# Self-attention of a fused decoder: queries and values padded by the load, values product ahead of the turns, norm work behind the shift, filler matmuls in the first waits

## What was changed

The host lays out queries and values with their zeros and ones in place, and DMA brings them as they are used: 2.10 MB of queries that were not loaded before, and 2.36 MB of values where there were 1.05 MB. The clearing passes and copies on GpSimd and VectorE go. The token load moves up behind the second quad. In the loop of both attentions the values product of tile i-2 is issued ahead of the turn of tile i-1. The norm work of VectorE comes after the subtraction and the division. Filler matmuls (mask shape, into bank 7) stand before the first scores (8), after the first (2) and after the second (8) in self-attention, and after the second (6) in cross-attention.

```diff
+            def keep_streaming(n):
+                for _ in range(n):
+                    nc.tensor.matmul(bank[:, 7, :], ident_bf[:, :], mask_bf[:, 0, None, :].to_broadcast([P, 8, S]),
+                                     start=True, stop=True)
...
+            keep_streaming(fill[0])
             for i in range(n + 2):
                 if i < n:
                     scores(i)
                 if after_first and i == 0:
                     after_first()
+                if i < 2:
+                    keep_streaming(fill[1 + i])
                 if beside and i == n:
                     beside(0)
-                if 1 <= i <= n:
-                    turn(i - 1)
                 if beside and i == n + 1:
                     beside(1)
                 if i >= 2:
                     weigh(i - 2)
+                if 1 <= i <= n:
+                    turn(i - 1)
...
-                if also:
-                    also(i if i is not None else j + 3)
                 if i is not None:
                     link.wait(have_m)
...
                     nc.vector.tensor_tensor(work[:, j].rearrange("p (h d) -> p h d", d=HD), o_view(j)[:, :, 0:HD],
                                             r[:, :, None].to_broadcast([P, H, HD]), ALU.mult).then_inc(s["taken"], 1)
+                if also:
+                    also(i if i is not None else j + 3)
...
-                sp.dma_start(v_rows[:, 512 * q:512 * (q + 1)], io["v_self"][:, 512 * q:512 * (q + 1)]).then_inc(s_quad_in[q], 16)
-            sp.dma_start(x_tok[:, :, :], io["x"]).then_inc(s_x, 16)
+                sp.dma_start(q_diag[:, 4 * q:4 * q + 4], io["q_self"][:, 4 * q:4 * q + 4]).then_inc(s_q_in[q], 16)
+                sp.dma_start(v_pair[:, 8 * q:8 * q + 8], io["v_self"][:, 8 * q:8 * q + 8]).then_inc(s_quad_in[q], 16)
+                if q == 1:
+                    sp.dma_start(x_tok[:, :, :], io["x"]).then_inc(s_x, 16)
...
-            nc.gpsimd.memset(v_pair[:, :, :, :], 0.0).then_inc(s_v_clear, 1)
-            pool.wait_ge(s_v_clear, 1)
-            for h in (0, 1):
-                nc.gpsimd.memset(v_pair[64 * h:64 * h + 64, :, :, h * (HD + 1) + HD], 1.0).then_inc(s_v_clear, 1)
-                pool.wait_ge(s_v_clear, 2 + h)
...
-                   lambda i: pe.wait_ge(s_built, 2 * (i // 4) + 1), lambda i: pe.wait_ge(s_built, 2 * (i // 4) + 2),
-                   turn_first)
+                   lambda i: pe.wait_ge(s_q_in[i // 4], 16), lambda i: pe.wait_ge(s_quad_in[i // 4], 16),
+                   turn_first, fill=(8, 2, 8))
...
-                   after_first=lambda: queries(NQ - 1))
+                   after_first=lambda: queries(NQ - 1), fill=(0, 0, 6))
...
-            link(nc.vector.memset(q_diag[:, :, :, :], 0.0))
-            dve.wait_ge(s_v_clear, 3)
-
-            def build_quad(q):
-                dve.wait_ge(s_k_in[q], 16)
-                for rg, b in RG_B:
-                    last = cp(own_q(rg, b, 4 * q, 4), k_comp[rows_of(rg, b), 4 * q:4 * q + 4])
-                last.then_inc(s_built, 1)
-                dve.wait_ge(s_quad_in[q], 16)
-                for h in (0, 1):
-                    r = slice(64 * h, 64 * h + 64)
-                    last = cp(v_pair[r, 8 * q:8 * q + 8, :, h * (HD + 1):h * (HD + 1) + HD],
-                              v_rows[r, 512 * q:512 * (q + 1)].rearrange("p (b a e) -> p b a e", a=H // 2, e=HD))
-                last.then_inc(s_built, 1)
...
             def norm1(i):
-                if i % 4 == 1 and i // 4 + 1 < NQ:
-                    build_quad(i // 4 + 1)
...
-            build_quad(0)
```

More of the change, by code:

```diff
@@ L156, in build @@
         hT = sb("hT", [2, FC, 512])
-        v_rows = hT[:, 1].rearrange("p f n -> p (f n)")
         hT_flat = hT[:, :, :, :].rearrange("p a f n -> p (a f n)")
@@ L261, in build @@
         s_quad_in = [sem(f"quad_in{q}") for q in range(NQ)]
-        s_built, s_v_clear = sem("s_built"), sem("s_v_clear")
+        s_q_in = [sem(f"queries_in{q}") for q in range(NQ)]
         s_w = sem("s_w")
@@ L354, in att_spread, with att_pe @@
                     after(i)
-        def att_pe(pe, s, n, mask_lhs, mask_of, seed, have_q=None, have_v=None, beside=None, after_first=None):
+        def att_pe(pe, s, n, mask_lhs, mask_of, seed, have_q=None, have_v=None, beside=None, after_first=None, fill=(0, 0, 0)):
+            def keep_streaming(n):
+                for _ in range(n):
+                    nc.tensor.matmul(bank[:, 7, :], ident_bf[:, :], mask_bf[:, 0, None, :].to_broadcast([P, 8, S]),
+                                     start=True, stop=True)
             def put_mask(bk):
@@ L1728, in lay_out @@
     a["k_self"] = xr.reshape(P, NT, 2, S)
-    a["v_self"] = x.reshape(B, S, H // 2, 2, HD).transpose(3, 1, 0, 2, 4).reshape(P, B * (H // 2) * HD)
+    k = a["k_self"].reshape(2, 2, 32, NT, 2, S)
+    q = np.zeros((2, 2, 32, NT, 2, 2, S), np.float32)
+    for b in (0, 1):
+        q[:, b, :, :, :, b] = k[:, b]
+    a["q_self"] = q.reshape(P, NT, 2, P)
+    v = np.zeros((2, S, B, H // 2, 2, HD + 1), np.float32)
+    for h in (0, 1):
+        v[h, :, :, :, h, 0:HD] = x.reshape(B, S, H // 2, 2, HD)[:, :, :, h].transpose(1, 0, 2, 3)
+        v[h, :, :, :, h, HD] = 1.0
+    a["v_self"] = v.reshape(P, B, H // 2, VW)
     a["ctxT"] = c.reshape(T, D).T
```

## The program it belongs to

```python
def _L0_attn_ref(src, ...):
    q = k = v = src.reshape(B, S, 16, 8)                 # no projections
    scores = q . k, -1e9 where |q_pos - k_pos| > 32
    attn = softmax(scores) @ v
    x = _layernorm(src + attn, ln1_g, ln1_b)
    ff = maximum(x @ W1 + b1, 0) @ W2 + b2
    return _layernorm(x + ff, ln2_g, ln2_b)
x = _layernorm(x + _L0_attn_ref(x, ...))
x = _layernorm(x + _L0_xattn_ref(x, ctx_1024, ...))      # 16 heads, window of 16, causal
```

## Baseline

| what | before |
|---|---|
| device time, median of 3 (lowest to highest) | 535.43 us (526.42 to 540.83) |
| the profiled execution: its time, its span | 526.4 us, 524.5 us |
| mean granted TensorE clock | 0.827 |
| busy: TensorE matmul, VectorE, ScalarE, GpSimd | 71%, 59%, 36%, 36% of the span |
| TensorE work on one tile at the full clock: mask, scores, turn, values | 0.54 + 1.09 + 1.09 + 1.04 us |
| cross-attention loop, two tiles in the middle (subtraction at 186.21 to the one at 193.99) | 7.78 us |
| value copies of a quad (L1271), two of 0.42 us and the step between | 0.86 us |
| loads and stores of the first 60 us | 15.03 MB, 333 to 470 GB/s from 9 to 40 us |

### Profiler output for the unedited kernel

How to read it: one execution, slowest core, us unless ns; L and a number is a source line. 1 busy time by engine, 2 the same in 40 slices (tenths; PEclk the granted TensorE clock), 3 DMA queues, 4 the chain that set the end, 5 groups by cost and what they waited for, 6 DMA issues and landing times.

```text
span 524.5 us, 8125 instructions
## 1 busy us (share of the span) xinstructions
PE 369.9 (71%) x3089; PEld 269.6 (51%) x3089; DVE 308.9 (59%) x958; ACT 188.9 (36%) x312; POOL 187.0 (36%) x213
## 2 busy tenths in 40 slices
PE   1688797899559899974139848881565457887682
PEld 0465566566326667763125625661454446874552
DVE  6777787877747877695920000012788788755315
ACT  0334435344574555521024314220635333041322
POOL 5231232713325222030665666752542211620003
PEclk9998999799978999995558979987677755697677
DMA  8992000000000000020011111114200000000002
GB/s 277 422 382 66 1 1 1 2 2 1 1 1 1 1 1 3 2 61 21 0 40 41 44 43 40 56 35 129 58 1 1 0 2 0 2 0 0 1 0 81
DMA packets 17718, 23.88 MB, mean 46 GB/s; under 512 B 2320, under 2 KB 13712, under 8 KB 17040
## 3 DMA queue, kind: packets, MB, share of 16 engines
q1 hardware_dynamic: 15632, 19.16, 10.5%
q0 software_dynamic: 2048, 4.20, 2.8%
HBM read 17.06 MB, written 6.29 MB: 45 GB/s over the span
## 4 chain that ended last, share of the span: by engine, by line
PE 45%; DVE 25%; ACT 12%; issue 7%; POOL 5%; another core or an unknown queue 3%; DMA 2%; SPq 0%; DVEq 0%; POOLq 0%; ACTq 0%
PE bank L883 5%; PE bank L380 4%; PE bank L403 4%; DVE probs L479 4%; PE bank L390 4%; PE bank L890 4%; ACT probs L438 4%; PE bank L781 3%; PE bank L791 3%; PE bank L361 3%; DVE neg_max L450 3%; ACT q_diag L1119 3%; PE bank L759 2%; PE bank L539 2%
## 5 line engine op out<-in xcount | busy, mean ns | idle before, releaser
L351 POOL TENSOR_TENSOR scratch<-k_comp,con 128x512 f32<-128x512 f32 x32 | 33.6, 1051 | 91.9 <-PE bank L380 91.8
L450 DVE TENSOR_REDUCE neg_max<-bank 128x16 f32<-128x1024 f32 x34 | 41.6, 1223 | 39.4 <-PE bank L380 39.3
L390 PE MATMUL bank<-con,probs 128*128 128x128 f32 x272 | 38.9, 288 | 23.7 <-ACT probs L438 23.6
L523 POOL TENSOR_SCALAR var_e<-mv 128x4 f32<-128x4 f32 x32 | 8.5, 265 | 128.8 <-DVE mv L1504 56.6
L438 ACT ACTIVATE probs<-probs 128x1024 f32<-128x1024 f32 x34 | 35.9, 1056 | 45.6 <-DVE probs L479 45.6
L427 ACT COPY probsT<-bank 128x1024 f32<-128x1024 f32 x34 | 34.4, 1012 | 47.8 <-PE bank L390 47.8
L1484 DVE TENSOR_TENSOR probsT<-bank,mb 128x512 f32<-128x512 f32 x7 | 4.8, 692 | 76.1 <-remote 42.9
L390 PEld LDWEIGHTS bank<-con,probs 128*128 128x128 f32 x272 | 30.6, 146 | 36.9 <-ACT probs L438 34.3
L539 PE MATMUL bank<-con,x_tok 128*128 128x128 f32 x80 | 20.9, 365 | 34.9 <-DVE x_tok L501 19.3
L883 PE MATMUL bank<-probs,mw 128*128 128x512 f32 x64 | 34.1, 682 | 12.2 <-ACT probs L1159 9.0
L380 PE MATMUL bank<-scratch,q_diag 64*128 64x256 f32 x272 | 42.7, 436 | 0.0
(11 more groups left out here) (270 smaller groups left out, 745.6 us busy)
## 6 DMA issues: line engine op xcount, KB each, us to landing
mw<-in_mw SPq DMA_DIRECT2D x2, 2048.0 KB, 14.0
choice_rows<-hT SPq DMA_DIRECT2D x1, 2048.0 KB, 13.2
con<-in_const SPq DMA_DIRECT2D x1, 1328.5 KB, 11.0
k_comp<-in_k_self SPq DMA_DIRECT2D x4, 256.0 KB, 4.6
hT<-in_v_self SPq DMA_DIRECT2D x4, 256.0 KB, 5.2
x_tok<-in_x SPq DMA_DIRECT2D x1, 1024.0 KB, 9.3
ctxT<-in_ctxT SPq DMA_DIRECT2D x1, 1024.0 KB, 8.2
token_rows<-x_tok SPq DMA_DIRECT2D x4, 256.0 KB, 2.3
```

The lines of the kernel that those rows point to most:

```text
L351: mult(k_heads[:, i % 2], k_comp[:, i, :, None, :].to_broadcast([P, 2, HG, S]), hm, ALU.mult).then_inc(s["spread"], 1)
L390: last = nc.tensor.transpose(bank[:, 4 + hp // 4, (hp % 4) * P:(hp % 4 + 1) * P], probs[:, i % 2, hp * P:(hp + 1) * P], ident)
L450: have_m = link.mark(nc.vector.tensor_reduce(m, sc, AX, ALU.max, negate=True))
```

## A guess before measuring

It took a chain of waits, no full engine, to bound self-attention. Gains of 3 us at tile 8 grow to 9 by the loop's end; 2 from the cross loop, 1.5 back for the clock: 9.5, so 526 us, range 515 to 534.

## Measured

Faster: a run takes 3.9% less time than it did.

The changed kernel takes 511.55 us, the median of ten runs (504.57 to 514.51), against 533.72 us before (526.42 to 541.21); the ratio is 0.9606, with a 95% interval of 0.9537 to 0.9675. It is about 21 us faster. The profiled execution of after took 509.16 us (span 507.3 us), that of before 526.4 us (span 524.5 us), 17.2 us apart. The profile of before is the fastest of its ten executions, so the pair of traces shows a little less than the medians do; 17.2 us lies just short of the near end of the interval (17.3). Of one experiment, the padded loads alone, a slower execution was profiled; its trace is used only up to the feed-forward.

The account below looks back on a forecast made before the run.

Parts of the forecast that it names:

- the forecast of 9.5 us: Whole kernel: 9 us gained by the self-attention loop's end, 2 us from the cross loop, 1.5 us back for the clock.
- TensorE's floor of 3.76 us a tile: Both attention loops: TensorE's work sets 3.76 us a tile, against 4.19 in self-attention and 3.89 in the cross loop.
- the forecast's 0.13 a tile: Cross loop: a tile goes from 3.89 us to TensorE's 3.76, which gives 2 us in all.
- VectorE's floor of 3.85 us: Self-attention loop: VectorE with norm work needs some 3.85 us a tile against 4.19, about 0.35 us gained a tile.
- 6 less 1.5: Tile 8's maximum to the feed-forward: the gain grows from 3 to 9 us, less 1.5 for the clock; 4.5 us.
- two copy pairs of 2.51: Self-attention loop behind tile 8's maximum: two pairs of query and value copies (1.65 and 0.86 us) leave VectorE.
- a clock that drops: TensorE in the changed kernel's stall for the weights: its clock drops, which gives 1.5 us back.
- The start: First scores: without clearing and first copies, and with fillers, they begin near 10 us and last 1.1; some 3.5 us gained.
- The wait for the weights: VectorE at tile 7: last weight lands near 47 us, tile 8's maximum starts near 47.5; 3 us of gain kept.
- The other side: Whole kernel: weights land after 60 us, TensorE's clock halves, cross-loop fillers lie on the path; 539 us, slower by over 2% 0.06.

## Afterwards

### Why the prediction was wrong

The prediction was 526 us with a range of 515 to 534, and the kernel came to 511.55. Its direction and its mechanism were right; the gains of the two attention loops were sized at about half. In the two traces, the forecast of 9.5 us stands against 17.2. Of the 7.7 us between them 3.3 lie in the cross loop (5.3 for 2) and 3.85 between tile 8's maximum and the feed-forward (8.35 for 4.5). The terms that were off: the least time of a tile in the cross loop (1.9 us) and in self-attention (1.5), the first tiles of the cross loop (1.5), and the end of the self-attention loop, which was not in the sum (2.1).

**The main cause of the outcome.** Issuing the values product of tile i-2 ahead of the turn of tile i-1 puts it into TensorE's wait for the exponential. Put alone into the kernel before, it gave a ratio of 0.9753 (0.9553 to 0.9952), which is some 13 us, and shortened the cross-attention loop from 56.23 to 50.93 us, second to last maximum; the full change has 50.94. Taken out of the full change, the kernel rose from 511.55 to 520.61 us. Up to the last maximum of the cross loop the traces show 16.9 us gained by the whole change, 8.6 by the new order alone, and 6.9 by all the rest without it: the order is the largest part, about half. The gains of the other parts lie in self-attention. The padded loads alone gave 0.9886 (0.9842 to 0.9929), about 6 us, of which the traces show 2.0 ahead of the feed-forward. Putting the norm work back ahead of the subtraction took the full change from 511.55 to 515.0 us, which the spread of the times alone would not show, and moved the start of the feed-forward from 82.11 to 85.49 us. The parts share the same waits, so their prices don't add up: with the old order the norm work's new place, together with the fillers, moved that start from 91.58 to 84.96 us, about twice as much.

**Where it failed: TensorE's floor of 3.76 us a tile.** The prediction took this as the least time that TensorE needs for a tile. It measured 3.56 us. The prediction summed the lengths of mask, scores, turn and values as the chain of waits of before gives them (0.54 + 1.09 + 1.09 + 1.04), and took 0.13 us a tile for what the cross loop could gain, 2 us. The lengths of turn and scores hold the end of the group, for which another engine waits there. In a stream the next group starts over that end: 0.93 us after the turn began, not 1.09, and 1.06 after the scores. The kernel before showed this already, in every second tile, where TensorE did not wait (its timeline, cross loop):

```profile
180.69 1.09 PE L390 MATMUL bank<-con,probs 128*128 128x128 f32 x8 [0.37 <-ACT probs L438]
181.71 1.11 PE L403 MATMUL bank<-v_pair,probsT 128*64 128x18 f32 x32
182.75 0.60 PE L361 MATMUL bank<-mask_bf,ident_bf 128*128 128x512 bf16 x2
183.29 1.13 PE L380 MATMUL bank<-scratch,q_diag 64*128 64x256 f32 x8
184.35 1.09 PE L390 MATMUL bank<-con,probs 128*128 128x128 f32 x8
```

From turn to turn that is 3.66 us, start to start. The changed kernel, same view:

```profile
173.60 1.11 PE L407 MATMUL bank<-v_pair,probsT 128*64 128x18 f32 x32
174.65 1.09 PE L394 MATMUL bank<-con,probs 128*128 128x128 f32 x8
175.58 0.59 PE L365 MATMUL bank<-mask_bf,ident_bf 128*128 128x512 bf16 x2
176.10 1.13 PE L384 MATMUL bank<-scratch,q_diag 64*128 64x256 f32 x8
177.16 1.11 PE L407 MATMUL bank<-v_pair,probsT 128*64 128x18 f32 x32
```

That is 3.56 us. The 0.33 us a tile against 3.89 before are two things: the wait of every second turn (0.37 us and the end of the scores that it exposes, 0.22 a tile), and 0.1 us mostly because a turn holds TensorE 0.93 us when the mask follows it, where it held it 1.02 with the values behind. The last ten steps of the loop give 3.2 us of the 5.3 at this rate, for 1.3 by the forecast's 0.13 a tile. The first four give the other 2.1: there tiles of the kernel before took 3.91 to 4.76 us and not 3.89, with waits for the exponential of up to 1.02 us, and those of the changed kernel 3.77 to 3.91. The Trainium skill says the same in general ("TensorE: Matmul & The Clock Gate", section "Step-by-step: what each phase is for"): the drain of one matmul overlaps the fill of the next, so that an isolated matmul costs more than one in a stream. The trace agrees: a turn takes 1.09 us to its end, and in the stream the next group starts 0.93 to 1.02 us after it.

**VectorE's floor of 3.85 us was too high too.** In the changed kernel VectorE does not pause between the maxima of tiles 13 and 14 (66.88 and 70.51), and the tile takes 3.63 us. Over the seven tiles from 8 to 15 the 0.22 us make 1.5. From tile 8's maximum to tile 15's the kernel before needed 33.51 us and after 27.28: 6.2 us, where 6 less 1.5 had been put down. These are 3.9 us from the pace (4.19 to 3.63), 4.2 mostly from the copies, less about 2 for the clock behind the wait (tiles 8 to 10 took 9.19 us, where two tiles at full speed take 7.1). The prediction's 6 is not the sum of its own terms: eight tiles at 0.34 and two copy pairs of 2.51 make 7.7, and only one pair, at 55.76 us, stood behind tile 8's maximum.

**A copy pair cost more than its own 2.5 us.** The prediction put a clock that drops into the changed kernel alone. The kernel before had it too, behind the pair at 55.76 us (its timeline):

```profile
61.43 1.09 PE L390 MATMUL bank<-con,probs 128*128 128x128 f32 x8 [3.35 <-ACT probs L438]
...
63.68 1.04 PE L361 MATMUL bank<-mask_bf,ident_bf 128*128 128x512 bf16 x2
64.65 2.08 PE L380 MATMUL bank<-scratch,q_diag 64*128 64x256 f32 x8
```

TensorE stood still for 3.35 us, the granted clock of 63 to 66.8 us was 0.55, close to the 1.2 GHz level, and mask and scores took twice their time. The two tiles from 54.46 us on took 12.31 us, 3.9 more than the 8.38 of two tiles without copies.

**What it left out: the end of the self-attention loop.** From tile 15's maximum to the feed-forward it took 10.09 us before and 7.97 after. With the norm work back in its old place it is 9.66: tile 15's subtraction and the last division, which the feed-forward waits for, stood behind norm operations of other tiles, for 0.9 and 0.8 us. With the old order instead it is 8.41. The 2.1 us were not in the sum.

**The start: right in sum, wrong in parts.** The forecast was 3.5 us, from scores that begin at 10 us and last 1.1, with fillers to raise the clock. They begin at 8.57 and last 2.08, as long as before; the first maximum comes 3.8 us earlier. The eight fillers did not make the first scores faster, and without any fillers the kernel took 509.72 us, ratio 0.9615 (0.9466 to 0.9764), the same within the interval. What gives the 3.8 us is that no clearing and no copies stand ahead of the scores: with the padded loads alone and no fillers the first maximum came at 11.27 us for 14.50.

**The wait for the weights: right.** The prediction had the last weight land near 47 us and tile 8's maximum at 47.5; measured 46.59 and 46.86. It had TensorE's clock drop in that pause, and a granted clock of 0.50 was seen behind it. It took the wait as given, though VectorE needs only the norm rows there. With a semaphore of its own for the norm rows, and the same bytes loaded, the kernel took 496.54 us, ratio 0.9422 (0.9356 to 0.9489): the feed-forward started at 70.5 us instead of 82.11. So the change gained 21 us in spite of a wait that cost about 10 more.

**The other side** that the prediction named, slower through weights that land after 60 us and fillers on the path, came only in small parts: the weights landed at 46.6 us. The clock did fall to 0.50 behind the wait, for about 2 us. The fillers of the cross loop did lie on its path: at a granted clock of 0.50 the six took 2.74 us in the three other variants that had them, and the step from the second to the third maximum 5.19 to 5.38 us, against 3.66 without fillers. In the profiled execution of the changed kernel they took 1.47 us and the step 3.77.

What stays open is the difference between the 17.2 us of the two traces and the 21 us of the ratio; the interval of the ratio is 17.3 to 24.7 us. The stages behind the cross loop take 308.93 and 308.64 us in the two traces, and 306.7 to 314.7 in the other runs, with mean granted clocks of 0.834 to 0.804; nothing in the change acts there.

### What to carry to other kernels

A pipelined engine's work per tile is read start to start, from a tile in which it did not wait, and not as a sum of the lengths that the chain of waits shows; those hold the ends that a stream hides. What follows a group also matters, so a new order has its own time per tile. If an engine works in order and waits for the newest data every second tile, issue the work on older data ahead of that wait. Before more bytes are put ahead of other loads, look for a wait that asks for all of them when it needs one. Work that leaves TensorE standing is priced with the slow tiles behind it: here 2.5 us of copies cost 3.9. Matmuls that only fill a wait are held against what queues behind them when the clock is still low.

### What was not expected of the hardware

VectorE's first two casts, 128x128 each, took 2.28 and 2.21 us before, while GpSimd cleared the value buffer for 3.94 us, and 0.23 and 0.22 us after, without that clearing; they ended as the clearing did. The Trainium skill ("SBUF — State Buffer", section "Summary: rules for kernel authors") names a case in which VectorE and GpSimd block each other fully, the second to issue waiting for the first. The trace fits that, though which of its conditions held isn't shown by any run here.

In both traces TensorE's first matmuls took twice their later time (the first scores 2.03 us against 1.09), while the granted clock of those stretches is given as 1.00. There the lengths have to be believed: the eight fillers ahead of the first scores took 3.57 us, the eight behind the second scores 1.90.
